# Moving the loop's boundary into the experts' stretch, with tails, gates, router and statistics in other steps

## The edit

The pass gets one more step (35), and the loop's boundary is put between steps j = 7 and j = 8 of the experts: the loop's body is now steps 24 to 34 of one pass and steps 0 to 23 of the next. In the attention stretch the tail of a batch is one step shorter: att's transpose, attT and output now share a step, and heads_back comes ahead of the transposes. The statistics and the normalisation of layer one for the group of the next pass (`nxt`) run in steps j = 13 to 15 instead of steps 0 and 1. ACT writes qa and the broadcast gate g1r, which DVE wrote before. The router and its weights, hidden matmuls and experts come one step later, the query, key and value projections for the next pass one or two steps earlier.

```diff
-TASKS = {"ctx": 1, "x": 2, "keys": 3, "vals": 4, "queries": 5, "scores": 6, "exps": 7, "turn": 8, "sum": 9,
-         "x1": 11, "gate": 12, "weigh": 13, "x3": 14, "route": 15}
+TASKS = {"ctx": 0, "x": 1, "keys": 2, "vals": 3, "queries": 4, "scores": 5, "exps": 6, "turn": 7, "sum": 8,
+         "x1": 11, "gate": 13, "weigh": 14, "x3": 16, "route": 17}
+CUT = SLOTS + 8
...
-    STEPS = SLOTS + HN + 2
+    STEPS = SLOTS + HN + 3
...
-            with eng.Fori(1, NG - 1) as t:
-                iteration(t, t + 1, t, t - 1)
...
+            iteration(1, 2, 1, 0, 3, 0, CUT)
+            with eng.Fori(2, NG - 2) as t:
+                iteration(t - 1, t, t - 1, t - 2, t + 1, CUT, STEPS)
+                iteration(t, t + 1, t, t - 1, t + 2, 0, CUT)
+            iteration(NG - 3, NG - 2, NG - 3, NG - 4, NG - 1, CUT, STEPS)
...
@@ ACT
+                    end = ending(k, 1, groups)
+                    if end is not None:
+                        transposed_out(t, *end)
                     now = unit(k - 2, groups)
                     if now is not None:
                         copy_transposed(t, *now)
...
+                if k == TASKS["queries"]:
+                    act.wait_ge(qa_p, at(a, "qa_p", 1))
+                    nc.scalar.activation(qa[:], four(psA), ACT.Identity, bias=qa_b[:, 0:1],
+                                         scale=float(P) ** -0.5).then_inc(qa_s, 1)
...
-                    nc.scalar.activation(g1[:], psA[:, 0:GROUP], ACT.Relu, bias=ff_bg1[:, 0:1],
-                                         scale=1.0 / TOK).then_inc(g1_s, 1)
+                    nc.scalar.activation(g1r[:], psA[:, 0:GROUP].rearrange("p (b o) -> p b o", o=1)
+                                         .broadcast_to([P, GROUP, P]), ACT.Relu, bias=ff_bg1[:, 0:1],
+                                         scale=1.0 / TOK).then_inc(g1r_s, 1)
...
@@ DVE
-                    end = ending(k, 3, groups)
-                    if end is not None:
-                        normalise_batch(t, *end)
                     now = unit(k, groups)
                     if now is not None:
                         less_maximum(t, d_, *now)
-                    end = ending(k, 2, groups)
+                    end = ending(k, 0, groups)
+                    if end is not None:
+                        head_out(t, d_, *end)
+                    end = ending(k, 1, groups)
                     if end is not None:
                         head_add(t, c, d_, *end)
                         statistics_batch(t, *end)
-                    end = ending(k, 0, groups)
+                    end = ending(k, 2, groups)
                     if end is not None:
-                        head_out(t, d_, *end)
+                        normalise_batch(t, *end)
...
+                    if nxt is not None and j == 13:
+                        statistics(nxt, 0)
+                    if nxt is not None and j == 15:
+                        normalise(nxt, 0)
...
@@ PE
                         scores(t, c, d_, *now)
+                    end = ending(k, 0, groups)
+                    if end is not None:
+                        heads_back(t, *end)
+                    end = ending(k, 1, groups)
+                    if end is not None:
+                        pe.wait_ge(at_s, at(t, "at_s", batch(*end) + 1))
+                        nc.tensor.transpose(psX[:, 0:P], att[:].rearrange("p h c -> p (h c)"),
+                                            ident[:]).then_inc(at_p, 1)
                     now = unit(k - 2, groups)
                     if now is not None:
                         transpose_probs(t, c, d_, *now)
                     now = unit(k - 3, groups)
                     if now is not None:
                         values(t, c, d_, *now)
-                    end = ending(k, 2, groups)
+                    if d_ is not None and 1 <= j < HN + 1:
+                        hidden(t, c, d_, j - 1)
+                    if d_ is not None and j >= 4 and j % 2 == 0:
+                        expert(t, a, c, d_, (j - 4) // 2)
+                    end = ending(k, 1, groups)
                     if end is not None:
                         output(t, *end)
...
-                if c is not None:
+                if end_ == STEPS and c is not None:
 
                     scores(t + 1, None, c, 1, 0)
```

More of the change, by code:

```diff
@@ L125, in build @@
         xa_b = sb("xa_b", [P, 3])
+        qa_b = sb("qa_b", [P, 1])
         bvrep = sb("bvrep", [P, P])
@@ L183, in build @@
         pooled = sb("pooled", [P, GROUP])
-        g1 = sb("g1", [P, GROUP])
         g1r = sb("g1r", [P, GROUP, P])
@@ L292, in build @@
         g1_p = sem("g1_p", 1)
-        g1_s = sem("g1_s", 1)
         g1r_s = sem("g1r_s", 1)
@@ L350, in turns @@
         def turns(eng, iteration):
-            iteration(-1, 0, None, None)
-            iteration(0, 1, 0, None)
-            with eng.Fori(1, NG - 1) as t:
-                iteration(t, t + 1, t, t - 1)
-            iteration(NG - 1, None, NG - 1, NG - 2)
-            iteration(NG, None, None, NG - 1)
+            iteration(-1, 0, None, None, 1)
+            iteration(0, 1, 0, None, 2)
+            iteration(1, 2, 1, 0, 3, 0, CUT)
[3 more added lines that the diff above has]
+            iteration(NG - 3, NG - 2, NG - 3, NG - 4, NG - 1, CUT, STEPS)
+            iteration(NG - 2, NG - 1, NG - 2, NG - 3, None)
+            iteration(NG - 1, None, NG - 1, NG - 2, None)
+            iteration(NG, None, None, NG - 1, None)
         @block.sync
@@ L454, in add_bias, with iteration @@
                                         ALU.add).then_inc(done, 1)
-            def iteration(t, a, c, d_):
+            def iteration(t, a, c, d_, nxt, first=0, end_=STEPS):
                 groups = (c, d_)
-                for k in range(STEPS):
+                for k in range(first, end_):
                     j = k - SLOTS
-                    if a is not None and k == 0:
-                        rstd_of(a, 0)
+                    if nxt is not None and j == 14:
+                        rstd_of(nxt, 0)
                     if a is not None and k == 1:
@@ L490, in iteration @@
                                                 bigt[:].broadcast_to([P, GROUP * KEYS]), ALU.mult).then_inc(mb_s, 1)
+            rstd_of(0, 0)
             turns(gp, iteration)
@@ L504, in _ @@
             nc.scalar.activation(wvo[:], psX[:, 0:P], ACT.Copy).then_inc(fold_s, 1)
-            act.wait_ge(fold_s, 3)
+            act.wait_ge(fold_s, 4)
             def top_exp(g, which):
@@ L533, in iteration @@
                         probabilities(t, d_, *now)
-                    end = ending(k, 1, groups)
-                    if end is not None:
-                        transposed_out(t, *end)
                     if a is not None and k < SLOTS:
@@ L541, in iteration @@
                         nc.scalar.activation(XD[:], four(psA), ACT.Copy).then_inc(xds, 1)
-                    if a is not None and k == TASKS["weigh"] + 2:
+                    if a is not None and k == TASKS["weigh"] + 1:
                         top_exp(a, 0)
-                    if d_ is not None and k == TASKS["route"] + 1:
+                    if d_ is not None and k == TASKS["route"]:
                         top_exp(d_, 1)
-                    if d_ is not None and 0 <= j < HN:
-                        gelu(t, d_, j)
+                    if d_ is not None and 1 <= j < HN + 1:
+                        gelu(t, d_, j - 1)
                     front(a, c, d_, j)
-                if c is not None or d_ is not None:
+                if end_ == STEPS and d_ is not None:
                     nc.scalar.activation(table[:], epst[:, 0:1], ACT.Exp)
@@ L629, in front @@
             def front(a, c, d_, j):
-                if j == 3 and d_ is not None:
+                if j == 4 and d_ is not None:
                     act.wait_ge(wt_p, at(d_, "wt_p", 1))
@@ L641, in front @@
                     v_copy(1, psT[:, 1, :], KEYS, vc_s)
-                if j == 7 and c is not None:
+                if j == 6 and c is not None:
                     act.wait_ge(xqp, at(c, "xqp", 1))
                     nc.scalar.activation(XQ[:], four(psX), ACT.Copy).then_inc(xqs, 1)
+                if j == 7 and c is not None:
                     act.wait_ge(mtp, at(c, "mtp", 1))
                     nc.scalar.activation(mzT[0:KEYS], four(psO)[0:KEYS], ACT.Copy).then_inc(mts, 1)
-                if 11 <= j < 11 + GROUP and a is not None:
-                    b = j - 11
+                if 10 <= j < 10 + GROUP and a is not None:
+                    b = j - 10
                     act.wait_ge(bc_s, at(a, "bc_s", 3))
@@ L653, in front @@
                                              bias=kb_b[:, b, r:r + 1], scale=rmask[:, r:r + 1]).then_inc(k_s, 1)
-                if j == 15 and a is not None:
+                if j == 14 and a is not None:
                     act.wait_ge(v_p, at(a, "v_p", 1))
@@ L676, in _ @@
                                     ALU.mult).then_inc(fold_s, 1)
```

(47 more changed lines are left out.)

## What the kernel has to compute

```python
x = x + L0_xattn(ctx, ctx, L(x))      # one head of 128 over 120 context keys; Wk, Wv, Wq, Wo
x = x + L0_ffn(L(x))                  # pooled gate picks 2 of 4 experts for each sequence, mixes their
                                      # Wq, Wk, Wv, then self-attention with 16 heads of 8, and Wo
x = x + L1_xattn(L(x), ctx, mask)     # 16 heads of 8 over 120 context keys, masked
x = x + L1_ffn(L(x))                  # router: top 2 of 8 experts for each token,
                                      # hidden 256, exact GELU, weighted sum
```

## Where the time went without the edit

| what | value |
|---|---|
| time, median of 3 runs | 2053.89 us (2048.16 to 2064.76) |
| the profiled execution's own time | 2066.5 us |
| its span | 2064.7 us |
| PE busy | 1800.0 us (87%) |
| DVE busy | 1378.6 us (67%) |
| ACT busy | 1211.0 us (59%) |
| granted TensorE clock, mean | 0.9 |
| chain that ended last | PE 62%, DVE 21%, issue 9%, ACT 6% |

### Profiler output for the unedited kernel

How to read it: one execution, slowest core, us unless ns; L and a number is a source line. 1 busy time by engine, 2 the same in 40 slices (tenths; PEclk the granted TensorE clock), 3 DMA queues, 4 the chain that set the end, 5 groups by cost and what they waited for, 6 DMA issues and landing times.

```text
span 2064.7 us, 38902 instructions
## 1 busy us (share of the span) xinstructions
PE 1800.0 (87%) x12692; PEld 1156.7 (56%) x12692; DVE 1378.6 (67%) x4034; ACT 1211.0 (59%) x2883; POOL 238.3 (12%) x416
## 2 busy tenths in 40 slices
PE   2578998989899898988989899899988989999997
PEld 1345555656555565655556555565655656565555
DVE  1567757676675767667676775766767576776663
ACT  1356566566555657565565655655565565656753
POOL 2010101101010010101101010120101101110100
PEclk9788899999889999988999889997999899879998
DMA  3000000000000000000000000000000000000000
GB/s 102 10 6 11 6 12 6 17 6 6 16 2 17 6 17 6 6 12 6 17 6 8 15 1 17 6 17 6 6 12 6 17 6 12 1 1 11 2 6 5
DMA packets 36568, 23.12 MB, mean 11 GB/s; under 512 B 10976, under 2 KB 35712, under 8 KB 36096
## 3 DMA queue, kind: packets, MB, share of 16 engines
q1 hardware_dynamic: 36352, 20.24, 3.4%
HBM read 16.04 MB, written 4.19 MB: 10 GB/s over the span
## 4 chain that ended last, share of the span: by engine, by line
PE 62%; DVE 21%; issue 9%; ACT 6%; DVEq 1%; SPq 1%; DMA 0%; POOL 0%; ACTq 0%; POOLq 0%
PE psS L970 25%; PE psT L1144 10%; PE psA L970 10%; DVE nm L839 7%; PE psO L970 5%; PE psX L970 4%; ACT km L652 3%; DVE wc L961 3%; PE psX L1178 2%; PE psT L970 2%; ACT hid L626 1%; DVE sd L851 1%; DVE X L886 1%; DVE bst L685 1%; DVE nm L843 1%
## 5 line engine op out<-in xcount | busy, mean ns | idle before, releaser
L839 DVE TENSOR_REDUCE nm<-psS 128x4 f32<-128x480 f32 (+1 forms) x512 | 341.8, 668 | 255.0 <-PE psS L970 229.5
L559 ACT ACTIVATE pt<-psT 128x1024 f32<-128x1024 f32 (+1 forms) x256 | 262.2, 1024 | 364.1 <-PE psT L1144 363.7
L1144 PEld LDWEIGHTS psT<-ident,pr 128*120 128x120 f32 (+1 forms) x2048 | 261.8, 158 | 206.1 <-issue 142.5
L970 PE MATMUL psS<-km,qg 32*128 32x480 f32 (+1 forms) x1024 | 336.2, 738 | 27.7 <-DVE sd L851 27.5
L1144 PE MATMUL psT<-ident,pr 128*120 128x128 f32 (+1 forms) x2048 | 329.3, 313 | 0.5 <-ACT pt L559 0.5
L575 ACT ACTIVATE pr<-psS,nm 128x120 f32<-128x120 f32 (+1 forms) x1024 | 288.3, 371 | 12.2 <-DVE nm L843 11.2
L626 ACT ACTIVATE hid<-psS,mo_b 128x512 f32<-128x512 f32 x256 | 178.9, 699 | 160.8 <-PE psS L970 158.0
L970 PE MATMUL psS<-XD,mo_w 128*128 128x512 f32 x512 | 255.8, 603 | 0.1
L568 ACT ACTIVATE pr<-sd 128x512 f32<-128x512 f32 (+1 forms) x256 | 157.2, 614 | 119.5 <-DVE sd L851 119.5
L851 DVE TENSOR_TENSOR sd<-psS,nm 128x512 f32<-128x512 f32 (+1 forms) x256 | 172.8, 675 | 27.5
L970 PE MATMUL psO<-pt,vz 128*32 128x128 f32 (+1 forms) x4096 | 181.5, 300 | 4.9 <-ACT pt L559 4.9
(11 more groups left out here) (156 smaller groups left out, 2416.5 us busy)
## 6 DMA issues: line engine op xcount, KB each, us to landing
X<-in_x SPq DMA_DIRECT2D x16, 256.0 KB, 2.5
out_x<-X SPq DMA_DIRECT2D x16, 256.0 KB, 3.8
ctx_in<-in_ctx SPq DMA_DIRECT2D x16, 240.0 KB, 2.9
msk_in<-in_mask SPq DMA_DIRECT2D x16, 240.0 KB, 2.6
mo_w<-in_mo_w SPq DMA_DIRECT2D x2, 1024.0 KB
ff_w<-in_ff_w SPq DMA_DIRECT2D x1, 768.0 KB
xa_w<-in_xa_w SPq DMA_DIRECT2D x1, 256.0 KB
xb_w<-in_xb_w SPq DMA_DIRECT2D x1, 256.0 KB
```

Of the source, the lines that this page charges most:

```text
L559: nc.scalar.activation(pt[i % 2][0:nk], psT[0:nk].rearrange("p a (h t) -> p (a h) t", t=P), ACT.Copy).then_inc(pt_s, 1)
L839: nc.vector.tensor_reduce(m, src, AX_X, ALU.max, negate=True).then_inc(nm_s, 1)
L970: return nc.tensor.matmul(out, lhsT, rhs, start=start, stop=stop, **kw)
L1144: last = nc.tensor.transpose(psT[0:nk, h // 4, (h % 4) * P:(h % 4 + 1) * P], pr[i % 2][:, h, 0:nk], ident[:])
```

## Expected

PE was taken to bound the experts' stretch, PE-DVE handoffs the attention stretch. 3 + 2.5 + 1 + 1 - 2 = 5.5 us a body, over some 16 bodies 88 us: 2053.9 to 1966 us, 8 in 10 between 1915 and 2025.

## Timing with the edit

The kernel now needs 1.4% less time.

The changed kernel takes 2022.73 us in the median (2019.93 to 2032.24) against 2053.89 us (2048.16 to 2064.76): a ratio of 0.9856, 95% interval 0.9807 to 0.9905. It is faster by about 1.4%, where 4.3% had been forecast. The ratios compare fast executions alone, and on a later chip the kernel before took 2017.65 to 2058.59 us at a mean granted clock of 0.929 to 0.905, five of its 13 executions lying over 1.5% above its fastest and so left out, so that the same change gave 0.9954 (0.9915 to 0.9994) there, at 2021.03 to 2030.68 us. The gain is thus about 0.5% on one chip and 1.4% on another, less than the kernel before moves by itself.

A forecast was written before the change was run, and what follows sets the result against it.

The forecast's parts named there:

- The tail one step shorter: Attention stretch: heads_back and masked_v stop waiting 2.4 and 1.5 us for the previous batch's residual add; 2.5 us back a body.
- The gate: The gate's two PE waits, 1.3 and 1.0 us, shrink as ACT writes g1r itself; 1 us back a body.
- Boundary and statistics: Old boundary and first scores: moving the boundary, and the layer-one statistics into the experts' stretch, gives 3 us back a body.
- The new boundary: Inside the PE-bound experts' stretch: the moved loop boundary must be paid there, some 1.5 us a body.
- The clock: Body's first 20 us, at a granted clock of 0.72 and 0.77 after the thin start: 1 us back a body.
- Tighter tails: Tails with attT and output in one step: new waits for ACT's attT, perhaps 0.5 us a body.
- The way to the other side: Experts' boundary stall 3 us, clock falls, output waits for attT every batch: 1.5 us a body added, about 2078 us; slower 0.06.

## Afterwards

### Why the prediction was wrong

The time fell from 2053.89 to 2022.73 us (ratio 0.9856), in the direction foretold, but only by 31 us of the 88 us forecast, just inside the upper bound of 2025 us. **The main cause is that the shortened tails and the shifted gate, router, expert and projection steps lose in the experts' stretch about what the attention stretch gains.** In the mean of 13 passes the attention stretch fell from 81.9 to 69.4 us and the experts' stretch rose from 41.5 to 50.6 us. With the boundary, the statistics, the two copies moved to ACT (qa and g1r) and the first cross-attention's steps changed, and tails, gate, router, experts and projections left in their old steps, the kernel took 1995.3 us where the whole change took 2023.7 us on the same chip. There the attention stretch took 76.3 us against 69.3 us, and the experts' stretch 41.6 us against 50.4 us.

Point by point:

- *The tail one step shorter takes PE's waits for the residual add away, 2.5 us a pass.* Right. These waits, 2.4 and 1.5 us, are gone from the trace of after, and with the tails put back they stand there with 3.5 us.
- *The gate: 1 us.* Right in mechanism: the waits for pooled and g1r, 1.3 and 1.0 us, are gone. That for g1r is gone also with the gate left in its old step and g1r written by ACT.
- *Boundary and statistics: 3 us.* The boundary alone measured a ratio of 0.9977 (0.9948 to 1.0007); with the statistics, ACT's copies and the earlier cross-attention steps 0.9839 (0.9719 to 0.9959). The old boundary put back into the change gave 2056.4 us, slower than the kernel before on that chip. So it matters, but only together with the rest.
- *The new boundary costs 1.5 us in the PE-bound stretch.* Wrong, it costs nothing that shows: PE's branch took 208 ns instead of 3339, and with the boundary alone moved the experts' stretch took 41.6 us as before.
- *The clock: 1 us.* Mis-sized. The attention stretch had 23.6 us at the half clock (granted clock 0.5, 1.2 of 2.4 GHz) in a pass and now has 5.0. Over the whole profiled run PE's busy time fell by 65.8 us for the same matmuls, while its idle time rose by 30.4 us. The gain that was measured is therefore a gain of clock, and not of idle time, which the forecast had summed: in the mean pass PE's idle time rose from 12.4 to 14.4 us, the half clock fell from 23.6 to 13.4 us, and the pass from 123.4 to 120.0 us. The runs on a later chip agree: an execution of the kernel before with a mean granted clock of 0.929 took 2017.65 us, and nine of the changed kernel with 0.931 to 0.933 took 2021.03 to 2026.52 us. How much of the 65.8 us is the change, and how much that the profiled execution before had a low clock (0.900), was not separated.
- *Tighter tails make new waits for attT, perhaps 0.5 us.* **This is the step that failed.** In the pass read from the trace the new waits in the first part of the experts (from the first hidden matmul to the mask's transposes) are 9.1 us: 2.6 for att, 2.1 for attT, 1.5 for xn, 2.9 for X of the bias sum. The forecast took the experts' stretch for bound by PE and named attT alone. But the last two batches' tails lie there, where DVE also mixes the weights (12 + 4 operations, 10.7 us in that pass) and ACT waits for the input of the router's exponential (2.74 us) and loads the table of gelu (1.28 us) ahead of attT. Before, att's transpose stood behind the step's hidden matmuls and output a step later; now the transpose stands ahead of them and output in the same step, and PE stands. The waits for xn and X stand at other steps: the change moved xn's transposes from step j = 7 to 6, and the bias sum from j = 5 to 6, so that only one step is left to the mask's transposes at j = 7. For these the forecast had no term.
- *The way to the other side: PE stalls 3 us at the boundary, the clock falls in the experts, output waits for attT in every batch.* It came in part. There was no such stall, but the experts' stretch now has 8.4 us at the half clock in a pass, where it had none. Output waited for attT once in a pass, 2.1 us, and not in every batch.

What these 9.1 us consist of was taken apart. With most of the mixing left out PE's idle time in the first part of the experts fell in the mean from 8.4 to 6.1 us only, so 2.3 us are queueing behind the mixing: all of the wait for xn, and a part of that for att. The waits for X (2.9 us) and attT (2.1 us) stayed as they were. With GpSimd's bias additions moved away from the mixing the idle time stayed at 8.4 us: the wait for xn went, and that for X grew to 4.4 us. Which of tails, gate, router or the order of mask and bias sum holds how much of the rest was not separated.

Idle time mostly costs twice. In most runs a stretch that idled more also ran longer at the half clock: in the experts 0.0 us at 1.6 us of idle time, 3.7 at 6.1, and 7.9 to 9.7 at 7.6 to 8.4; in the attention stretch 23.6 at 10.8, 20.7 at 9.3, 17.1 at 8.3, and 4.7 to 13.4 at 5.8 to 7.0. The Trainium skill, "TensorE: Matmul & The Clock Gate", section "What's actually happening", says that the clock is set by how busy PE has been recently; these numbers agree in the main. But they also show that it is no fixed price: with little mixing the attention stretch had the same idle time as in the change (5.8 against 6.0 us) and 13.4 us at the half clock against 5.0, so that 2.4 us of idle time saved in the experts gave a pass only 0.6 us shorter. Why the half clock fell on other places there stays open. Nor does the half clock always cost time: 11 of the 13 passes of after took 25.3 us for the first part of the experts, five of them with 9.1 to 9.2 us idle and under 1 us at the half clock, six with 7.5 us idle and over 4 us at it. There the waits for DVE and ACT set the length, and not PE.

### What to carry to other kernels

When a tail is made shorter by a step, look at every stretch in which it runs, above all the one where the engine that feeds it has other work in its queue: there an in-order PE behind late links can lose more than the step saved (here 8.8 us in the experts' stretch for 7.0 us in the attention stretch). Sum PE's idle time and its time at the half clock by stretch before and after; a change can be faster with more idle time, and a saving of idle time can be given back by the clock. Do the parts of such a change one by one, as here the part without the tails and their steps was 1.4% faster than the whole.

### What the runs showed of the hardware

- **PE's branch.** At the old boundary it took 3339 ns in the median (3447 with the rest of the change), at the new one 208 ns; the instruction queue q8 moved 2.23 MB in the kernel before, 2.20 MB in the change with the old boundary, 0.52 MB in the change, and 0.43 MB with the new boundary alone. The Trainium skill, "Runtime: NRT & Kernel Launch", section "Instruction fetch mechanics", says that a taken branch to a page not at hand waits for a fetch. The old boundary agrees with that; why the new one, a taken branch as well, hardly waits was not tried.
- **GpSimd holds DVE up.** With the mixing cut to 16 columns, the same four operations took 0.66 us alone and 2.75 us while GpSimd added biases:

```profile
827.24 0.66 DVE L965 SCALAR_TENSOR_TENSOR wc<-ff_w,wgt,wc 128x16 f32<-128x16 f32 x4
...
832.06 2.50 POOL L456 TENSOR_TENSOR XB<-X,brow 128x512 f32<-128x512 f32 x2
832.13 2.75 DVE L965 SCALAR_TENSOR_TENSOR wc<-ff_w,wgt,wc 128x16 f32<-128x16 f32 x4
```

  The Trainium skill, "SBUF — State Buffer", section "Who interferes with whom", says that a DVE instruction with two SBUF inputs contends with a GpSimd instruction that reads SBUF; the trace agrees, and with GpSimd's additions moved away from the mixing its mean of 819 ns fell to 668 ns.
- **The clock's pattern repeats.** Twelve of the passes with little mixing took 119.42 to 119.53 us, each with 17.1 us at the half clock; passes of after differ (117.75 to 126.02 us) with 6.8 to 27.3 us at the half clock, though each executes the same loop body. What makes one kernel repeat and the other not was not tried.
